# Pair products in 32-column strips spread over the next tile, with two picked tables and a shorter last tile

### What is the reference?

```python
e = jnp.stack([tbl_0[ids[:, 0]], ..., tbl_26[ids[:, 26]]], axis=1)          # 2048 x 27 x 128
inter = jnp.einsum('bfd,bgd->bfg', e, e)[:, TRIU_I, TRIU_J]                 # 2048 x 351
h = jnp.concatenate([e.reshape(2048, -1), inter, dense_ctx], axis=1)        # 2048 x 3823
h = jnp.maximum(h @ W_top1 + b_top1, 0.0)                                   # 3823 x 512
h = jnp.maximum(h @ W_top2 + b_top2, 0.0)                                   # 512 x 256
y = h @ W_top3                                                              # 256 x 1
```

### What does the change do?

A pair product becomes one matmul a sample, with 32 columns of weights (27 and 5 of the next sample) and 27 moving columns. Four consecutive ones write to four strips of 32 PSUM partitions, at the same columns. Twenty stand behind a tile's last group and twelve behind each of the next tile's first nine features. VectorE transposes the products straight out of PSUM; the copies of the rounds are gone. Pick now runs in every tile from 2 to 14, by turns for features 26 and 24, each for its own tile and the next; the tables are loaded behind all the weights. SyncE's row loads serve six tiles. The gather ring has eight slots. Contexts come in one load, and in the last tile the second bias is a matmul and some work is reordered.

```diff
-    RING = 6
+    RING = 8
...
-    HALVES = 2
-    ROUNDS = 4
+    QUARTERS = 4
+    ROUNDS = 1
...
+    STEP = 32
+    SPREAD = 3 * FEATS
+    FIRST_PRODUCTS = 5
...
-    PICKED = NF - 1
-    TABLE_AFTER = 15
+    PICKED = [NF - 1, NF - 3]
+    PICK_FROM = 2
...
-    FETCH_TILES = [4, 6, 9, 11, 14]
+    FETCH_TILES = [4, 6, 8, 11, 13, 15]
...
-    def picks_start(t):
-        return t % 2 == 0
+    def picks(t):
+        return PICK_FROM <= t < LAST
...
-        emb = [sb(f"emb_{k}", [P, P, SLOT]) for k in range(2)]
+        emb = [sb(f"emb_{k}", [P, P * NF + SLOT - NF]) for k in range(2)]
+        emb_rows = [e[:, 0:P * NF].rearrange("p (b f) -> p b f", f=NF) for e in emb]
...
-        STAGED = W1_CHUNKS[:TABLE_AFTER] + TABLE_HALVES + W1_CHUNKS[TABLE_AFTER:] + W2_PAIRS
+        STAGED = W1_CHUNKS + W2_PAIRS + TABLE_HALVES
...
+        def product_columns(k):
+            return p_prod[:].rearrange("p b n -> p (b n)")[:, k * STEP:k * STEP + NF]
+        def all_products():
+            return p_prod[:].rearrange("p b (k c) -> p c (b k)", c=STEP)
...
             def products_to_rows(t):
-                dve.wait_ge(second_copied, (t + 1) * ROUNDS * HALVES)
+                dve.wait_ge(round_done, (t + 1) * ROUNDS)
...
-                nc.vector.transpose(products[:, 0:NF - 1, :], prod[:, 1:NF, :]).then_inc(rows_done, 1)
+                nc.vector.transpose(products[:, 0:NF - 1, :], all_products()[:, 1:NF, :]).then_inc(rows_done, 1)
...
-            def pair_products(t, r):
...
-                for j in range(BLOCKS):
-                    for h in range(HALVES):
-                        b = h * 2 * ROWS_Q + 2 * (r * BLOCKS + j)
-                        x = emb[t % 2][:, b:b + 2, :]
-                        last = nc.tensor.matmul(
-                            bank[h * 2 * SLOT:(h + 1) * 2 * SLOT, j * 2 * NF:(j + 1) * 2 * NF],
-                            x.rearrange("p b f -> p (b f)"), x[:, :, 0:NF], start=True, stop=True)
-                last.then_inc(round_done, 1)
+            def pair_products(t, first, end):
+                for k in range(first, end):
+                    if k == 0:
+                        pe.wait_ge(group_copied, (t + 1) * GROUPS)
+                        wait(pe, rows_done, 2 * t)
+                    for q in range(QUARTERS):
+                        b = q * ROWS_Q + k
+                        last = nc.tensor.matmul(product_columns(k)[q * SLOT:(q + 1) * SLOT, :],
+                                                emb[t % 2][:, b * NF:b * NF + SLOT], emb_rows[t % 2][:, b, :],
+                                                start=True, stop=True)
+                    if k == ROWS_Q - 1:
+                        last.then_inc(round_done, 1)
+            def products_upto(f):
+                return FIRST_PRODUCTS + (ROWS_Q - FIRST_PRODUCTS) * min(f, SPREAD) // SPREAD
+            def layer1_and_products(t, g):
+                for k in range(FEATS):
+                    f = g * FEATS + k
+                    layer1_group(t, g, [k])
+                    pair_products(t - 1, products_upto(f), products_upto(f + 1))
...
             def last_tile(t):
...
                 layer1_group(t, 6)
+                layer1_group(t, 7)
                 transpose_group(t, 8)
-                for r in range(ROUNDS):
-                    pair_products(t, r)
                 layer2(t - 1)
-                layer1_group(t, 7)
+                pair_products(t, 0, ROWS_Q)
```

More of the change, by code:

```diff
@@ L35, in dlrm_tower @@
     HID2 = w2.shape[1]
-    TILES = B // P
-    CTX = ctx_rows.shape[1]
-    assert D == P and B % P == 0 and TILES % 2 == 0 and TILES >= 6 and NF == 27
+    CTX = ctx_rows.shape[2]
+    assert ids.shape[0] == P and D == P and TILES % 2 == 0 and TILES >= 6 and NF == 27
     assert HID1 == 512 and HID2 <= 512 and HID1 % P == 0
@@ L42, in dlrm_tower @@
     ROWS_I = NF // 3
-    assert CTX == NF
+    assert CTX <= NF
     ROW = DELTAS + 1
@@ L65, in dlrm_tower, with pick_number, picked, own_feats @@
     ORDER = [(t, n) for t in range(TILES) for n in (LAST_SEQUENCE if t == LAST else SEQUENCE) if t or n != "pairs"]
-    PICKED = NF - 1
-    TABLE_AFTER = 15
-    PICK_ROWS = tables[PICKED].shape[0] // PICK_CHUNKS
-    assert PICK_ROWS * PICK_CHUNKS == tables[PICKED].shape[0] and PICK_ROWS <= P
-    picked_t = ids_rows.rearrange("(t b) -> t b", b=2 * P)
+    PICKED = [NF - 1, NF - 3]
+    PICK_ROWS = tables[PICKED[0]].shape[0] // PICK_CHUNKS
+    assert PICK_ROWS <= P and all(tables[f].shape[0] == PICK_ROWS * PICK_CHUNKS for f in PICKED)
+    PICK_FROM = 2
     FETCHED = NF - 2
-    FETCH_TILES = [4, 6, 9, 11, 14]
+    FETCH_TILES = [4, 6, 8, 11, 13, 15]
     FETCH_ROWS = tables[FETCHED].shape[0]
     LOADED = 32
-    def picks_start(t):
-        return t % 2 == 0
+    def picks(t):
+        return PICK_FROM <= t < LAST
+    def pick_number(t):
+        return t - PICK_FROM
+    def picked(t):
+        return PICKED[t % 2] % FEATS
+    def own_feats(t, g):
+        return [k for k in range(FEATS) if not (g == GROUPS - 1 and picks(t - 1) and k == picked(t - 1))]
     def gathered_feats(t, g):
-        if g < GROUPS - 1:
-            return range(FEATS)
-        return [k for k in range(FEATS) if g * FEATS + k != PICKED
+        return [k for k in own_feats(t, g) if not (g == GROUPS - 1 and picks(t) and k == picked(t))
                 and not (g * FEATS + k == FETCHED and t in FETCH_TILES)]
-    ids_t = ids.rearrange("(t p) f -> p t f", p=P)
-    ctx_t = ctx_rows.rearrange("(t p) n -> p t n", p=P)
     out_t = out.rearrange("(t p) o -> t (p o)", p=P)
@@ L134, in dlrm_tower @@
         emb_high_f32 = emb_high[:].bitcast(F32)
[L136 to L140, removed]
+        ctx_sb = sb("ctx_sb", [P, TILES, CTX])
+        with nc.sbuf_tensor("hid1", [P, HID1], F32) as hid1:
+            pass
         products = sb("products", [P, WIDE, ROWS_Q])
         pairs = sb("pairs", [P, NF, ROW])
-        inter_high = sb("inter_high", [P, 3, P], F32R)
-        inter_low = sb("inter_low", [P, 3, P], F32R)
+        with nc.sbuf_tensor("inter_high", [P, 3, P], F32R) as inter_high:
+            pass
+        hid1_high = sb("hid1_high", [P, C1, P], F32R)
+        with nc.sbuf_tensor("inter_low", [P, 3, P], F32R) as inter_low:
+            pass
+        hid1_low = sb("hid1_low", [P, C1, P], F32R)
         inter_high_f32 = inter_high[:].bitcast(F32)
-        hid1 = sb("hid1", [P, HID1])
         hid1_t = hid1[:].rearrange("p (c b) -> p c b", c=C1)
-        hid1_high = sb("hid1_high", [P, C1, P], F32R)
-        hid1_low = sb("hid1_low", [P, C1, P], F32R)
         hid1_high_f32 = hid1_high[:].bitcast(F32)
@@ L164, in dlrm_tower @@
         group_gathered = [sem(f"group_gathered_{k}") for k in range(RING)]
-        ctx_loaded = [sem(f"ctx_loaded_{k}") for k in range(2)]
+        ctx_loaded = sem("ctx_loaded")
         pick_ids_loaded = sem("pick_ids_loaded")
+        fetch_ids_loaded = sem("fetch_ids_loaded")
+        rows_fetched = [sem(f"rows_fetched_{k}") for k in range(2)]
         next_high_done = sem("next_high_done")
@@ L215, in dlrm_tower @@
         W2_PAIRS = [("w2", c, P) for c in range(0, C1, 2)]
-        TABLE_HALVES = [("table", h, PICK_ROWS) for h in range(2)]
-        STAGED = W1_CHUNKS[:TABLE_AFTER] + TABLE_HALVES + W1_CHUNKS[TABLE_AFTER:] + W2_PAIRS
-        EARLY = NF + len(TABLE_HALVES)
+        TABLE_HALVES = [(k, h, PICK_ROWS) for k in range(2) for h in range(2)]
+        STAGED = W1_CHUNKS + W2_PAIRS + TABLE_HALVES
         pair_base = [c * K_PAIR for c in range(3)]
-        def staged_upto(f):
-            return f + len(TABLE_HALVES) * (f > TABLE_AFTER)
         CONSTS = 4
@@ L229, in bank_of, with pick_bank_of, own_range @@
             return p_group[ORDER.index((t, n)) % 2][:, 0:FEATS, :]
+        def pick_bank_of(t):
+            return p_group[ORDER.index((t, GROUPS - 1)) % 2][:, picked(t):FEATS + 1:FEATS - picked(t), :]
         def next_bank_of(t):
             return p_group[ORDER.index((t, GROUPS - 1)) % 2][:, FEATS, :]
[L234 to L235 removed]
+        def own_range(t, g):
+            feats = own_feats(t, g)
+            return slice(feats[0], feats[-1] + 1)
         def occupant_before(t, n):
             return ORDER[ORDER.index((t, n)) - 2]
[L240 to L241 removed]
         last_pairs_bank = [p_group[ORDER.index((LAST, GROUPS - 2)) % 2][:, 0, :], p_prod[:, 0, 0:P], p_prod[:, 1, 0:P]]
@@ L279, in load_weight @@
                     half = PICK_CHUNKS // 2
-                    src = tables[PICKED].rearrange("(c p) d -> p c d", p=PICK_ROWS)[:, c * half:(c + 1) * half, :]
+                    src = tables[PICKED[kind]].rearrange("(c p) d -> p c d", p=PICK_ROWS)[:, c * half:(c + 1) * half, :]
                     dst = w_stage[0:rows, slot, :].rearrange("p (c d) -> p c d", d=D)
@@ L377, in copy_whole @@
                     wait(act, round_done, (t - 1) * ROUNDS)
+                own = own_range(t, g)
                 f0 = g * FEATS
-                n = feats_in(t, g)
```

(136 more changed lines are left out.)

129 lines of the change are left out of this document (56 added, 73 removed).

### Where does the old version spend its time?

The page is one execution under the profiler, slowest core; times in us unless marked ns, Lnnn a source line. Parts: engine busy times, 40 slices in busy tenths (PEclk is TensorE's granted clock), DMA queues, the critical chain, the costliest instruction groups (busy, mean ns, idle before and its releaser), DMA issues.

```text
span 553.4 us, 12824 instructions
## 1 busy us (share of the span) xinstructions
PE 517.6 (94%) x4337; PEld 424.9 (77%) x4337; DVE 247.0 (45%) x501; ACT 256.7 (46%) x504; POOL 397.4 (72%) x415
## 2 busy tenths in 40 slices
PE   0777999999999999999999998999999998999996
PEld 0556788888888787888788787888878886788884
DVE  3564453535254343635235352543436353352554
ACT  3764555354444545344443533545453453534542
POOL 6777777777777777777777777777777777777700
PEclk9987999999999999999999999999999999999998
DMA  7886222222221222222221222222221222222200
GB/s 183 257 256 180 56 61 62 54 55 57 67 57 49 56 55 64 56 56 55 65 55 51 53 54 65 55 50 58 56 65 53 53 51 65 55 50 56 55 2 2
DMA packets 26553, 38.82 MB, mean 70 GB/s; under 512 B 12510, under 2 KB 16078, under 8 KB 26488
## 3 DMA queue, kind: packets, MB, share of 16 engines
q0 software_dynamic: 13152, 26.96, 19.0%
q1 hardware_dynamic: 10410, 9.95, 6.1%
q10 hardware_dynamic: 2926, 1.09, 0.8%
HBM read 37.96 MB, written 0.01 MB: 69 GB/s over the span
## 4 chain that ended last, share of the span: by engine, by line
PE 68%; POOL 17%; issue 6%; DMA 6%; ACT 1%; DVE 1%; SPq 0%; DVEq 0%; ACTq 0%
POOL gathered L331 17%; PE p_hid L712 15%; PE p_hid L714 15%; PE p_hid L713 15%; PE p_prod L784 10%; PE p_group L682 7%; DMA gathered<-tbl_dram,idx 4%; DMA w_stage<-w_dense_dram 2%; PE p_group L669 2%; PE p_group L670 2%; PE p_hid_t L749 1%; PE p_group L699 1%; ACT emb L380 1%; DVE w_low L495 0%; ACT emb_high L365 0%
## 5 line engine op out<-in xcount | busy, mean ns | idle before, releaser
L331 POOL DMA_INDIRECT gathered<-tbl_dram,idx x411 | 397.2, 966 | 127.2 <-issue 117.4
L712 PE MATMUL p_hid<-w_high,emb_high 128*128 128x512 f32 x424 | 180.7, 426 | 0.0
L714 PE MATMUL p_hid<-w_high,emb_low 128*128 128x512 f32 x424 | 168.4, 397 | 0.0
L713 PE MATMUL p_hid<-w_low,emb_high 128*128 128x512 f32 x424 | 167.1, 394 | 0.0
L510 DVE TENSOR_TENSOR emb_low<-p_group,emb_high 128x384 fp32r<-128x384 f32 x144 | 79.2, 550 | 153.2 <-ACT emb L380 152.7
L365 ACT ACTIVATE emb_high<-p_group 128x384 fp32r<-128x384 f32 x144 | 69.8, 484 | 154.5 <-PE p_group L682 137.9
L380 ACT ACTIVATE emb<-p_group 128x384 f32<-128x384 f32 x144 | 124.0, 862 | 0.0
L682 PE MATMUL p_group<-identity,gathered 128*128 128x128 f32 x411 | 73.1, 285 | 26.3 <-DMA gathered<-tbl_dram,idx 26.2
L714 PEld LDWEIGHTS p_hid<-w_high,emb_low 128*128 128x128 f32 x424 | 80.4, 190 | 19.0
L713 PEld LDWEIGHTS p_hid<-w_low,emb_high 128*128 128x128 f32 x424 | 81.2, 192 | 12.6
L712 PEld LDWEIGHTS p_hid<-w_high,emb_high 128*128 128x128 f32 x424 | 80.8, 191 | 12.1
(11 more groups left out here) (86 smaller groups left out, 369.0 us busy)
## 6 DMA issues: line engine op xcount, KB each, us to landing
fetched<-tbl_dram SPq DMA_DIRECT2D x640, 0.5 KB
w_stage<-w_dense_dram SPq DMA_DIRECT2D x27, 256.0 KB, 4.2
gathered<-tbl_dram,idx POOLq DMA_INDIRECT x411
pick_ids<-ids_rows_dram ACTq DMA_DIRECT2D x7, 125.0 KB
w_stage<-w_pairs_dram SPq DMA_DIRECT2D x3, 252.0 KB
w_stage<-w_dram SPq DMA_DIRECT2D x2, 256.0 KB, 3.7
w_stage<-tbl_dram SPq DMA_DIRECT2D x2, 250.0 KB
ctx_sb<-ctx_rows_dram ACTq DMA_DIRECT2D x14, 13.5 KB, 1.8
```

What stands on the lines that cost most here:

```text
L331: pool.indirect_dma_start(gathered[:, slot, k, :], None, tables[f], bass.IndirectOffsetOnAxis(ap=idx[:, t, f:f + 1], axis=0),).then_inc(gr ...
L712: nc.tensor.matmul(dst, high, w_high, start=start, stop=False)
L713: nc.tensor.matmul(dst, high, w_low, start=False, stop=False)
L714: return nc.tensor.matmul(dst, low, w_high, start=False, stop=stop)
```

### What were the times without the change?

| | |
|---|---|
| time, median of three runs | 555.79 us |
| time of the profiled execution | 555.39 us |
| its span | 553.4 us |
| mean granted TensorE clock | 0.987 of full speed |
| TensorE busy | 517.6 us (94%) |
| GpSimd busy | 397.4 us (72%) |
| ScalarE busy | 256.7 us (46%) |
| VectorE busy | 247.0 us (45%) |
| chain that ended last | PE 68%, POOL 17%, issue 6%, DMA 6% |

### What was predicted before the run?

The prediction took TensorE and GpSimd to bound the kernel between 57 and 527 us. Its terms, 553.4 - 6 + 11.5 - 5 - 16 - 2 = 536 us of span, gave 538 us of time, range 524 to 562.

### Did it help?

The edit cost 2.4% of the run time.

The changed kernel takes 568.42 us (median of nine runs) against 555.38 us for the kernel before: a ratio of 1.024, with a 95% interval of 1.022 to 1.026. The change makes it slower.

A forecast was written before the change was run, and what follows sets the result against it.

The forecast's parts named there:

- the likeliest case: Whole kernel: faster by over 2%, chance 0.60, against 0.26 for within 2% and 0.14 for slower.
- TensorE and GpSimd, which issues the gathers, are both the limit, and the time falls only as far as both fall: Between 57 and 527 us: either engine alone fills the stretch; GpSimd falls to about 527 us of span, TensorE to 536.
- The strips gain about 1 us a tile after paying for the extra switches, 16 us in all: Pair products on TensorE: four column strips in flight rather than two take about 1 us less a tile, -16 us.
- The picks add 11.5 us: Picks on TensorE: thirteen warm ones replace seven warm and one cold, each warm one 1.91 us, +11.5 us.
- The start shortens by 6 us: Start of the kernel: no cold pick, and two table loads moved behind the first tile, about 6 us less.
- The steady waits for gathers go away: Steady part on TensorE: waits for gathers, estimated at 5 us of the 26, disappear, -5 us.
- The last tile gains 2 us: After the last gather: the last tile's products are no longer copied through SBUF, about 2 us less.
- Slower only if a record keeps three quarters of its 33 ns: Strips, the rival: a fixed record cost makes them 2.1 us more a tile, about 587 us; slower had chance 0.14.

### Why was the prediction wrong?

The prediction was 538 us, from 524 to 562; the kernel takes 568.42 us. It is slower, where faster was the likeliest case.

The main cause of the measured outcome is the number of batches into which the strips are cut (a strip is the new matmul of one sample's pair products, 32 weight columns wide; it leaves two records in the trace). The changed kernel switches ten times a tile between strips and full-width matmuls, where the kernel before switched four times with its rounds of 32 records. With the strips in four batches and nothing else changed the kernel took 551.24 us, 17.2 us less than the 568.42 us of the change, and 0.8% less than the kernel before. That is more than the whole loss of 13 us.

Point by point:

- *TensorE and GpSimd, which issues the gathers, are both the limit, and the time falls only as far as both fall.* Right. GpSimd became earlier (two gathers after 512 us instead of eleven), and nothing was gained, because TensorE became later. With four batches of strips and pick (the one-hot matmuls that stand in for gathers) from one table alone, GpSimd was the limit again: 559.00 us, with 47.6 us of TensorE waiting for gathers.
- *The strips gain about 1 us a tile after paying for the extra switches, 16 us in all.* This is the step that failed. The streaming was even better than assumed: a strip record takes 0.011 us in a batch of 64, where one of the old records took 0.033 us (1.07 us for 32), so a tile's 256 records come to about 2.8 us against 4.3 us. But the switches were counted in words and not priced, though the timeline of TensorE before had the price:

```profile
314.73 0.40 PE L714 MATMUL p_hid<-w_high,emb_low 128*128 128x512 f32 x1
315.06 1.14 PE L784 MATMUL p_prod<-emb 128*64 128x54 f32 x32
...
316.43 0.48 PE L712 MATMUL p_hid<-w_high,emb_high 128*128 128x512 f32 x1
316.75 0.40 PE L713 MATMUL p_hid<-w_low,emb_high 128*128 128x512 f32 x1
316.98 0.40 PE L714 MATMUL p_hid<-w_high,emb_low 128*128 128x512 f32 x1
```

  A round of products starts 0.33 us behind the layer 1 matmul before it, and a layer 1 matmul after transposes stands 0.32 us ahead of the next one, where the others stand 0.23 us apart. In the trace of the change a batch costs 0.10 us before its first strip, 0.11 us behind its last and 0.11 us behind the first matmul after it, and the run with four batches puts each batch saved at 0.24 us net. Ten at that price are an estimated 2.4 us. Strips and layers together therefore cost 0.4 us a tile more than before instead of 1 us less (product rows 4.30 to 3.37 us, layer rows 23.47 to 24.81 us), some 5 us over thirteen of the sixteen tiles. With four batches the same rows come to 26.85 us against 27.77 before: the forecast gain of about 1 us a tile was there, with six switches fewer.
- *The picks add 11.5 us.* Right as a size: a tile spends 1.93 us on its pick. Whether they pay depends on the batches. With ten batches picking from the second table too costs 5.7 us (562.74 us without), with four it is worth 7.8 us (551.24 us with it, 559.00 without).
- *The start shortens by 6 us.* This step failed too. The first strips do start 7.1 us earlier (49.74 us, where the first products stood at 56.88 us), and nearly all of it was given back: TensorE then waits for gathers, which come 1.25 us apart as before. The rows of the change's timeline show the two longest of these waits, and the slow rate behind the second, where the granted clock is 0.50:

```profile
49.74 0.56 PE L749 MATMUL p_prod<-emb 128*32 128x27 f32 x40
51.71 0.52 PE L655 MATMUL p_group<-identity,gathered 128*128 128x128 f32 x3 [1.41 <-DMA gathered<-tbl_dram,idx]
...
69.21 0.86 PE L655 MATMUL p_group<-identity,gathered 128*128 128x128 f32 x3 [2.42 <-DMA gathered<-tbl_dram,idx]
69.72 0.78 PE L679 MATMUL p_hid<-w_high,emb_high 128*128 128x512 f32 x1
70.29 0.63 PE L680 MATMUL p_hid<-w_low,emb_high 128*128 128x512 f32 x1
```

  At the mark of the next tile (VectorE's copy of layer 1's sum, at 81.06 us before and 80.69 us after) the two kernels are 0.4 us apart.
- *The steady waits for gathers go away.* Right, at an estimated 7 us where 5 us were forecast (in the kernel before, thirteen tiles took 7.1 us more than as many without a wait): from 130 us to the last tile the change has none.
- *The last tile gains 2 us.* It lost instead. Behind the last of the thirteen tiles' marks the change takes 4.1 us more, 1.5 us of it up to the next mark (25.47 to 27.00 us) and 2.5 us behind that. The copies are gone, but two idle stretches are new:

```profile
544.89 0.50 PE L679 MATMUL p_hid<-w_high,emb_high 128*128 128x512 f32 x1 [1.33 <-DVE emb_low L495]
...
548.82 2.01 PE L749 MATMUL p_prod<-emb 128*32 128x27 f32 x215
553.09 0.56 PE L749 MATMUL p_prod<-emb 128*32 128x27 f32 x41 [2.27 <-issue]
```

  Layer 1's eighth group of features now comes so early that it waits for VectorE's low part, and the last tile's 128 strips in one piece break off for 2.27 us. A shorter idle stretch of before (0.86 us ahead of the products) is gone. Undoing the last tile's order alone was not tried.
- *Slower only if a record keeps three quarters of its 33 ns.* It kept a third, and the kernel is slower all the same. The rival that came true was not among those named: records that shrink, and edges that multiply.

### What carries over to other kernels?

Price a matmul shape by two numbers from the trace, the distance between its starts and what it adds at its edges; here 0.011 us a record and 0.24 us a batch, so that cutting 128 strips (256 records) into ten pieces cost an estimated 2.4 us, nearly as much as the 2.8 us of streaming them. Look for the cost of a new instruction also in the rows of its neighbours: the strips' own rows had become cheaper. Where two engines are equally late, relieve one of them only by as much as the other can follow: the same second table was worth 7.8 us with short matmul time and cost 5.7 us with long.

### What did the runs show of the hardware?

A strip record with half the moving columns and half the weight columns takes a third of the time (0.011 against 0.033 us, ends of the batches counted in; from start to start inside a batch, 0.009 against 0.030 us). The Trainium skill, "TensorE: Matmul & The Clock Gate", Part 3 (Packing small matmuls), says that matmuls into different column groups run concurrently, at some 4 ns from start to start. The trace fits an overlap of the four strips, as less than half the time is left where the columns are halved; but with all 128 rows in use and new weights for each matmul, records start 9 ns apart here. No run put the strips into the same columns, so that the overlap itself is argued and not shown.

Long dense batches break off. With a tile's 128 strips in one piece TensorE stops for up to 2.4 us in almost every tile, with no semaphore to wait for. The stop's place is fixed in the instruction stream and not in the batch: the changed kernel and those with four batches and with one batch a tile have equally many TensorE instructions and the same last tile, and in all three the stop in the last tile comes with 41 records left (2.27 us in the first, 2.05 in the second); from tile to tile of the run with one batch it wanders, and 75 records are left in one tile and 105 in the next. Batches of 64 records have no such stop: in the two runs with four batches the longest distance between two starts inside one is 0.30 us. The Trainium skill, "Runtime: NRT & Kernel Launch", section "Instruction fetch mechanics", says that an engine's instructions are brought in block by block while it works and that the cost of a block's edge is mostly hidden. The trace agrees on the blocks: the page of the changed kernel lists `q8 instruction: 51, 0.84 MB`, which is some 16 KB a packet. The trace's records of these packets also tie them to the stops. In the changed kernel one is under way from 550.41 to 551.68 us, and TensorE stands from 550.64 to 553.09 us, from one start to the next. Over the changed kernel and the four experiments there are 18 such distances of more than 0.7 us inside a batch, and each ends 1.3 to 1.6 us after a packet of this queue has come in, though these packets are under way for only a tenth of the time. So here, with a record every 9 ns, the cost isn't hidden. What was not tried is a run that keeps the batch long and lets the blocks come earlier.

Behind some of these stops, not all, layer 1 matmuls stand 0.43 us apart instead of 0.23. In the run with one batch a tile the stop from 322.31 to 324.20 us is followed by a granted clock of 0.50 at 327 to 328 us, the lower of TensorE's two levels (1.2 and 2.4 GHz), and by 0.99 at 328 to 329 us; the stop from 423.92 to 425.43 us is followed by no fall. The granted clock of that whole run was 0.973, against 0.991 for the change.
